# First key/value pieces loaded in halves, two more K/V steps ahead of x, and a weight split moved into the router's chain

## The chip, the cores and the metric

The kernel runs on one core of a Trainium2 chip. The metric is device time in microseconds (us) of one execution. TensorE (PE) does the matrix products, VectorE (DVE), ScalarE (ACT) and GpSimd (POOL) the rest, and SyncE (SP) issues most DMA transfers.

## The reference, cut to what matters

```python
# x: 2 x 32 x 512, ctx: 2 x 512 x 512
x = x + fake_quant(layernorm(x)) @ fake_quant(ctx)          # "mix"
x = x + attention(layernorm(x), 32 heads of 16)             # "ln1", "heads", "soft1", "pv1"
x = x + experts(layernorm(x), 16 experts, 2 of 4 groups, top 2, plus a shared one)   # "ln2", "route", "ffn1".."ffn4"
q = rmsnorm(layernorm(x) @ Wq.T)                            # 32 heads of 128; "ln3", "q0"
k, v = rmsnorm(ctx @ Wk.T), ctx @ Wv.T                      # 8 heads of 128 each: the K/V work
x = x + softmax(q @ k.T / sqrt(128) + mask) @ v @ Wo.T      # 16 units (8 K/V heads x 2 batches)
x = x + attention2(...);  x = x + ffn2(...)                 # short tail
```

The keys and values of the fourth line do not depend on x. They are the largest piece of matrix work, and the kernel spreads them over all the stages before their use.

## The kernel before, in words

Every engine runs its own list of instructions in the order written; engines meet at semaphores (`wait_ge`, `then_inc`). No planner is at work: the order is written out by hand.

**K/V work.** 32 units (`u`), each 128 rows of the context times 512 columns of a weight, in four weights ("parts") of eight units. Part 0 is a value weight, parts 1 and 2 are key weights, part 3 a value weight; units 8 to 23 are keys. A unit is four quarters (`kc`), so there are 128 quarters; a quarter is three matmuls, because both operands are cut into a high and a low half: high·high, high·low, low·high. Quarters 0 to 15 go through `kc` for units 0 to 3 together, and from quarter 16 on four quarters in a row make one unit. So units 4, 5, ... end at quarters 19, 23, ..., and unit u ends at quarter 4u+3. The table `FILL` (L61) says how many quarters PE does in each stage; `fill(name)` (L372) does them while PE would wait for another engine. ACT, DVE and POOL have an `evac(name)` at a place of their own lists for the units that end in that stage.

**Draining a unit.** For a key unit ACT copies it out (L1150) and sums squares in four pieces (L1158), POOL makes the scale (L1353, L1357), and DVE scales and turns it (L793, L798). DVE does this one unit late: when unit u ends it handles unit u-1. After units 4, 18 and 21 (`ACT_SPLIT_AFTER`, L149) ACT also makes the high half of the next piece of weight, and DVE the low half (`DVE_SPLIT_AFTER`).

**Splitting.** A piece of context or weight is loaded raw (`load_raw`, L292). ACT copies it into the high half (L1174, `high_done`), DVE subtracts to give the low half (L809, `low_done`). `wait_low(engine, i)` waits until i+1 low halves are made.

**Start.** PE first runs 101 dummy products of 44 columns (L417, `warm("first", ...)` at L445), then `first_products` (L400): for units 0 to 3 at `kc` 0 the four high·high, four low·high and four high·low products. Stages "start2" and "start3" follow, and then PE waits for the quantized x (`xq_ready`, L451). DVE makes xq between its splits of pieces 0 to 7 and of pieces 8 to 11; these last four are the second batch's context, which unit 4 needs at quarters 16 to 19 (L390).

**Layer norms.** In "ln2" and "ln3" PE fills, turns the normalised x (`turn_xn`, L422), does one more quarter ("ln2b", "ln3b") and then waits for `xT_ready`, which ACT gives with `copy_xT` (L1179). On ACT that copy stands behind `evac("ln2")` or `evac("ln3")` and ahead of `evac("ln2b")` or `evac("ln3b")`.

**Router.** DVE adds the bias (L934), ACT takes the exponential (L1235), DVE picks groups and experts (L938 to L966), then adds the bias to the first experts (`inner(0)`, L972) and makes the low halves of the third weight (pieces 14 and 15, L990). PE meanwhile runs the first expert products (L540), the quarters of "ffn1", more expert products, the shared one (L554), and waits at L557 until `inner(0)` has emptied bank 3.

**Cross-attention start.** PE does scores (L674), DVE takes scores off the bank with the mask and a row maximum (L1045), ACT takes the exponential (L1306), DVE divides by the sum (L1052, L1053), PE turns (L684), ACT copies (L1315), PE multiplies by the values (L693).

Of the kernel before, what the change touches and what calls it, by code (L numbers as in the profile page):

```python
# [23 lines left out]
P = 128  # L24
# [36 lines left out]
FILL = [("start", 4), ("start2", 4), ("start3", 6), ("quant", 4), ("quant2", 10), ("mix", 7), ("mix2", 1), ("ln1", 1), ("heads", 3), ("soft1", 7), ("pv1", 3),  # L61
        ("ln2", 11), ("ln2b", 1), ("route", 0), ("ffn1", 2), ("ffn2", 0), ("ffn3", 3), ("ffn4", 2), ("ln3", 6), ("ln3b", 1), ("q0", 5), ("rest", 43), ("last", 4)]
# [21 lines left out]
raw_in8 raw_in9 raw_in10 raw_in11 raw_in12 raw_in13 raw_in14 raw_in15 raw_in16 raw_in17 mask_in  # L84
x_up late_in ag_in last_in0 last_in1 row_means mean_step x_summed l1w_in0 l1w_in1 l1w_in2 l1w_in3 l1w_in4 out_done
slot0 slot1 slot2 slot3 slot4 slot5 item_used high_done low_done
# [4 lines left out]
router_done lg_ready re_done gate_ready gateT_psum gateT_ready  # L91
# [10 lines left out]
def build(nc, x_d, cst_d, fb_d, rw_d, ctx_d, kv_d, items_d, mask_d, late_d, ag_d, l1w_d, out_d):  # L102
    with ExitStack() as ctx:
# [46 lines left out]
        DVE_SPLIT_AFTER = {18: (16,), 21: (17,)}  # L150
# [123 lines left out]
        def wait_low(eng, i):  # L274

            eng.wait_ge(s["low_done"], i + 1)
# [5 lines left out]
        def _(sp):  # L282
# [9 lines left out]
            def load_raw(i):  # L292
                if i in ACT_LOADS:
                    return
                key, lo, n = PIECES[i]
                if key == ("w", 2):
                    wait_low(sp, 11)
# [17 lines left out]
            for i in range(8):  # L315
                load_raw(i)
            sp.dma_start(x[:, :], x_d).then_inc(s["x_in"], 16)
            sp.dma_start(cst[:, :], cst_d).then_inc(s["cst_in"], 16)
            for b in range(B):
                sp.dma_start(ctxn[:, 4 * b:4 * b + 4, :], ctx_d[:, 4 * b:4 * b + 4, :]).then_inc(s[f"ctx_in{b}"], 16)  # L320
                if b == 0:
                    for i in range(8, 12):
                        load_raw(i)
            load_raw(12)
            load_raw(13)
# [4 lines left out]
            for i in range(4, 9):  # L330
                load_item(i)
                if i == 6:
                    load_raw(14)
                    load_raw(15)
# [4 lines left out]
            load_raw(16)  # L339
            load_raw(17)  # L340
# [30 lines left out]
        def _(pe):  # L371
            def fill(name):  # L372
# [4 lines left out]
                for n in range(n0, n1):  # L377
# [9 lines left out]
                    if u == 0:  # L387
                        wait_low(pe, 2 * kc + 1)
                    if u == 4:
                        wait_low(pe, 8 + kc)  # L390
                    if kc == 0 and tile == 0 and part:
                        wait_low(pe, 11 + 2 * part)
                    hi, lo = (v[:, 512 * kc:512 * kc + 512] for v in hi_lo["w", part])
                    chi, clo = (v[:, 512 * kc + P * c:512 * kc + P * c + P] for v in hi_lo["c", b])
                    for q, (a, w) in enumerate(((chi, hi), (chi, lo), (clo, hi))):
                        mm = pe.matmul(unit_bank(u), a, w, start=(kc == 0 and q == 0), stop=(kc == KC - 1 and q == 2))  # L396
# [3 lines left out]
            def first_products():  # L400
# [7 lines left out]
                for c in range(4):  # L408
                    pe.matmul(unit_bank(c), clo[:, P * c:P * c + P], whi, start=False, stop=False)
                wait_low(pe, 1)  # L410
                for c in range(4):
                    pe.matmul(unit_bank(c), chi[:, P * c:P * c + P], wlo, start=False, stop=False)
# [32 lines left out]
            warm("first", 7, kn[:, 0, 0:256].bitcast(BF16), 44)  # L445
# [330 lines left out]
        def _(dve):  # L776
# [27 lines left out]
            def split(i):  # L804

                key, lo, n = PIECES[i]
                dve.wait_ge(s["high_done"], i + 1)
# [51 lines left out]
            for i in range(8):  # L859
                split(i)  # L860
# [21 lines left out]
            for i in range(8, 12):  # L882
                split(i)
            for b in range(B):
# [5 lines left out]
                split(12 + b)  # L890
# [49 lines left out]
            link(dve.tensor_reduce(gm, score.rearrange("p (g e) -> p g e", g=GROUPS), AX_X, ALU.max))  # L940
# [47 lines left out]
            evac("route")  # L988
            inner(0)
            split(14)  # L990
            split(15)
# [47 lines left out]

            for u in range(NU + 2):  # L1040
                if u < NU:
# [7 lines left out]
                if u >= 1 and u <= NU:  # L1049
                    v = u - 1  # L1050
                    dve.wait_ge(s["pexp_done"], v + 1)
                    link(dve.reciprocal(prc[:, v:v + 1], psm[:, v:v + 1]))  # L1052
                    dve.tensor_scalar(pb[v % 3], pb[v % 3], prc[:, v:v + 1], None, ALU.mult).then_inc(s["pn_ready"], 1)  # L1053
# [84 lines left out]
        def _(act):  # L1138
# [49 lines left out]
            for i in range(8):  # L1188
                split(i)
# [8 lines left out]
            for i in range(8, 12):  # L1198
                split(i)
# [5 lines left out]
            split(12)  # L1205
# [30 lines left out]
            split(14)  # L1236
            split(15)
# [239 lines left out]
```

## Time and profile before

| what | us |
|---|---|
| three runs | 233.86, 232.63, 232.36 |
| median | 232.63 |
| the profiled execution, its own time | 234.1 |
| span of its instructions | 232.3 |
| PE busy | 225.2 (97%) |
| DVE busy | 129.9 (56%) |
| ACT busy | 106.5 (46%) |
| POOL busy | 29.4 (13%) |
| mean DMA rate over the span | 246 GB/s |

The span runs from the first instruction to the last. The profiled execution's own time is 1.8 us more than that span and 1.5 us more than the median of the three runs. A busy PE is not always a fast one: products are pipelined, and how far apart they start tells the speed.

### The profile page before, as it was taken

To read this page: it belongs to the slowest core of one execution; us is meant where nothing else is said; L and a number is where in the kernel's file an instruction comes from. 1 tells how busy PE (TensorE), PEld (TensorE's weight loads), DVE (VectorE), ACT (ScalarE), POOL (GpSimd) and SP (SyncE) were. 2 spreads that over 40 slices of the span, in tenths; PEclk is the share of its full clock that TensorE was granted. 3 is DMA by queue.
4 is the path that set the end of the run, shared out by engine and by line. 5 is a ranking of instruction groups with operands and counts; after the bars stand their busy time and mean duration, and the time that the engine had idled before them with its cause. 6 is when DMAs were issued, how large, how long until landed. Compare 5 with 4: busy or idle time off the path is not lost.

```text
span 232.3 us, 4489 instructions
## 1 busy us (share of the span) xinstructions
PE 225.2 (97%) x1729; PEld 151.7 (65%) x1729; DVE 129.9 (56%) x347; ACT 106.5 (46%) x304; POOL 29.4 (13%) x49
## 2 busy tenths in 40 slices
PE   6999999999999999999999999999999999999993
PEld 6787776786745356653368888856776767756561
DVE  1789762885879751275355860027645535157852
ACT  4659514644774204073349832236674658202210
POOL 1000002042520100133322620000000000010000
PEclk9999999999999999999999999999999999999999
DMA  6999994952969999998996333409969990032000
GB/s 213 354 403 420 420 377 148 412 221 60 365 235 403 358 425 427 423 418 289 418 320 139 91 92 86 94 2 322 198 213 418 427 385 32 0 100 85 6 3 23
DMA packets 21830, 57.07 MB, mean 246 GB/s; under 512 B 2288, under 2 KB 13936, under 8 KB 16816
## 3 DMA queue, kind: packets, MB, share of 16 engines
q1 hardware_dynamic: 21296, 55.92, 66.8%
q10 hardware_dynamic: 512, 0.85, 1.0%
q8 instruction: 14, 0.23, 0.4%
q14 instruction: 8, 0.07, 0.1%
HBM read 52.44 MB, written 0.13 MB: 226 GB/s over the span
## 4 chain that ended last, share of the span: by engine, by line
PE 88%; DVE 4%; ACT 2%; issue 2%; DMA 2%; POOL 1%; DVEq 0%; POOLq 0%; ACTq 0%
PE ps L396 34%; PE ps L693 6%; PE ps L628 6%; PE ps L540 6%; PE ps L674 6%; PE ps L648 5%; PE ps L440 4%; PE ps L590 3%; PE ps L684 3%; PE ps L417 2%; DMA kT<-in_kv 2%; PE ps L661 2%; PE ps L618 1%; POOL sc L1357 1%; PE ps L406 1%
## 5 line engine op out<-in xcount | busy, mean ns | idle before, releaser
L396 PE MATMUL ps<-wsp,cts 128*128 128x512 f32 x372 | 89.5, 395 | 0.0
L396 PEld LDWEIGHTS ps<-wsp,cts 128*128 128x128 f32 x372 | 68.7, 188 | 17.0 <-issue 2.1
L1045 DVE CUSTOM_DVE_ANT_0 r<-ps,xnw 128x512 f32<-128x512 f32 x16 | 11.1, 691 | 34.0 <-PE ps L674 34.0
L1158 ACT ACTIVATE ksq<-kn 128x128 f32<-128x128 f32 x64 | 19.0, 298 | 0.5
L1306 ACT ACTIVATE r<-r,sc 128x512 f32<-128x512 f32 x16 | 11.6, 723 | 16.1 <-DVE sc L1045 16.1
L1163 ACT ACTIVATE V<-ps 128x512 f32<-128x512 f32 x16 | 9.3, 595 | 20.2 <-PE ps L396 20.2
L693 PE MATMUL ps<-r,V 128*128 128x128 f32 x128 | 17.0, 277 | 0.1
L1357 POOL TENSOR_TENSOR sc<-sc 128x4 f32<-128x4 f32 x16 | 16.7, 1043 | 1.3
L793 DVE TENSOR_SCALAR kn<-kn,sc 128x128 f32<-128x128 f32 x64 | 13.8, 279 | 5.2 <-POOL sc L1357 5.1
L674 PE MATMUL ps<-kT,r 128*128 128x512 f32 x32 | 16.5, 602 | 0.0
L693 PEld LDWEIGHTS ps<-r,V 128*128 128x128 f32 x128 | 15.5, 192 | 0.5 <-ACT r L1315 0.5
L1150 ACT ACTIVATE kn<-ps 128x512 f32<-128x512 f32 x16 | 9.5, 594 | 12.7 <-PE ps L396 12.6
L798 DVE STREAM_TRANSPOSE kT<-kn 128x512 f32<-128x512 f32 x12 | 13.3, 1110 | 0.4
L684 PEld LDWEIGHTS ps<-cst,r 128*128 128x128 f32 x64 | 7.8, 141 | 8.8 <-issue 4.6
L628 PE MATMUL ps<-ring,xT 128*64 128x512 f32 x56 | 12.7, 597 | 0.0
L1383 POOL TENSOR_TENSOR sc<-sc 128x1 f32<-128x1 f32 x2 | 1.1, 554 | 88.0 <-DVE sc L841 88.0
L1158 ACT ACTIVATION_READ_ACCUMULATOR ksq<-kn 128x1 f32 x64 | 11.9, 187 | 0.0
L1353 POOL TENSOR_SCALAR sc<-sc 128x4 f32<-128x4 f32 x16 | 4.1, 254 | 58.4 <-ACT ksq L1158 58.4
L540 PE MATMUL ps<-ring,xT 128*64 128x512 f32 x48 | 11.1, 596 | 0.0
L648 PE MATMUL ps<-ring,lastw 128*64 128x256 f32 x96 | 11.0, 382 | 0.0
L684 PE MATMUL ps<-cst,r 128*128 128x128 f32 x64 | 9.8, 275 | 0.5 <-DVE r L1053 0.4
L1315 ACT ACTIVATE r<-ps 128x512 f32<-128x512 f32 x16 | 9.3, 579 | 2.2 <-PE ps L684 2.1
(230 smaller groups left out, 294.4 us busy)
## 6 DMA issues: line engine op xcount, KB each, us to landing
ring<-in_items SPq DMA_DIRECT2D x28, 1024.0 KB, 9.0
lastw<-in_l1w SPq DMA_DIRECT2D x5, 1024.0 KB, 12.3
V<-in_items SPq DMA_DIRECT2D x4, 1024.0 KB, 8.9
kT<-kT SPq DMA_DIRECT2D x48, 64.0 KB, 2.0
kT<-in_kv SPq DMA_DIRECT2D x9, 256.0 KB, 8.0
V<-in_ctx SPq DMA_DIRECT2D x2, 1024.0 KB, 11.0
kT<-in_kv SPq DMA_DIRECT2D x4, 512.0 KB, 9.8
lastw<-in_items SPq DMA_DIRECT2D x2, 1024.0 KB, 8.0
```

What stands on the lines that cost most here:

```text
L396: mm = pe.matmul(unit_bank(u), a, w, start=(kc == 0 and q == 0), stop=(kc == KC - 1 and q == 2))
L540: mm = pe.matmul(ps[T * h:T * h + T, n, :], xT[:, 2 * a + k, :], w[:, k, h, :], start=(a == 0 and k == 0), stop=(a == 1 and k == 1))
L628: mm = pe.matmul(ps[T * h:T * h + T, (3, 4, 6, 7)[m], :], xT[:, 2 * a + k, :], w[:, k, h, :], start=(a == 0 and k == 0), stop=(a == 1 and ...
L648: mm = pe.matmul(halves(7)[h], otx[:, GH * g + j, :], w[:, j, 256 * h:256 * h + 256], start=(g == 0 and j == 0), stop=(g == KVH - 3 and j ...
L674: pe.matmul(bank(SBANKS[k % 3]), qTx[:, g, b, :], kT[:, g, b, :], start=True, stop=True).then_inc(s["sx_done"], 1)
L684: mm = pe.transpose(ps[:, (2, 5)[u % 2], P * j:P * j + P], pb[u % 3][:, P * j:P * j + P], ident)
L693: mm = pe.matmul(ps[:, 3 + u % 2, 0:P], V[:, g // 4, 4 * b + j, HD * (g % 4):HD * (g % 4) + HD], ptb[u % 2][:, P * j:P * j + P], start=(j ...
L793: ins = dve.tensor_scalar(cols, cols, rk[v % 2][:, g:g + 1], None, ALU.mult)
L798: dve.transpose(k_blocks[v // 4].rearrange("p g (j r c) -> p c g j r", c=4, r=S)[:, v % 4], kn[:, v % 3, :].rearrange("p (g j r) -> p g j ...
L1158: ins = act.activation(ksq[:, head], kn[:, k % 3, head], ACT.Square, scale=float(HD ** -0.5), accum_out=kms[k % 2][:, g:g + 1])
L1306: act.activation(pb[u % 3], pb[u % 3], ACT.Exp, bias=pmx[:, u:u + 1], scale=-1.0, accum_out=psm[:, u:u + 1]).then_inc(s["pexp_done"], 1)
L1357: pool.tensor_tensor(rk[k % 2], kms[k % 2], nhalf, ALU.pow).then_inc(s["rk_ready"], 1)
```

## The change

Piece numbers rise by two, because the first pieces of context ("c") and weight ("w") are each cut into two halves of 256 columns. ACT makes the high halves of the two context halves, DVE now makes those of the two weight halves with a copy. The first products become eight of 256 columns, then the same four and four of 512. The dummies have 46 columns in place of 44. "start3" has 8 quarters (6), "quant" 2 (4), "quant2" 12 (10), "rest" 41 (43), so that every stage from "quant2" to "q0" does quarters with numbers that are two higher. DVE's split of the first half of the third weight stands inside the router's chain, that of the second half ahead of `inner(0)`. In the cross-attention DVE divides unit 0 ahead of its step on unit 1's scores.

```diff
-FILL = [("start", 4), ("start2", 4), ("start3", 6), ("quant", 4), ("quant2", 10), ("mix", 7), ... ("rest", 43), ("last", 4)]
+FILL = [("start", 4), ("start2", 4), ("start3", 8), ("quant", 2), ("quant2", 12), ("mix", 7), ... ("rest", 41), ("last", 4)]
...
-        PIECES = [((name, 0), 512 * kc, 512) for kc in range(KC) for name in "cw"]
+        PIECES = [((name, 0), 256 * h, 256) for name in "cw" for h in range(2)]
+        PIECES += [((name, 0), 512 * kc, 512) for kc in range(1, KC) for name in "cw"]
...
-        ACT_LOADS = (1, 3, 5)
-        ACT_SPLIT_AFTER = {4: (13,), 18: (16,), 21: (17,)}
+        ACT_LOADS = (2, 3, 5)
+        ACT_SPLIT_AFTER = {4: (15,), 18: (18,), 21: (19,)}
...
-            for i in range(8):
+            for i in range(10):
                 load_raw(i)                                   # SP, ahead of x
...
-                        wait_low(pe, 2 * kc + 1)
+                        wait_low(pe, 2 * kc + 3)
                     if u == 4:
-                        wait_low(pe, 8 + kc)
-                    if kc == 0 and tile == 0 and part:
-                        wait_low(pe, 11 + 2 * part)
+                        wait_low(pe, 10 + kc)
+                    if kc % 2 == 0 and tile == 0 and part:
+                        wait_low(pe, 12 + 2 * part + kc // 2)
...
-                pe.wait_ge(s["high_done"], 2)
-                for c in range(4):
-                    pe.matmul(unit_bank(c), chi[:, P * c:P * c + P], whi, start=True, stop=False)
-                wait_low(pe, 0)
+                for h in range(2):
+                    pe.wait_ge(s["w_first"], h + 1)
+                    for c in range(4):
+                        if h == 0 and c % 2 == 0:
+                            pe.wait_ge(s["high_done"], c // 2 + 1)
+                        pe.matmul(unit_bank(c)[:, 256 * h:256 * h + 256], chi[:, P * c:P * c + P], whi[:, 256 * h:256 * h + 256],
+                                  start=(h == 0), stop=False, skip_group_check=True)
...
-            warm("first", 7, kn[:, 0, 0:256].bitcast(BF16), 44)
+            warm("first", 7, kn[:, 0, 0:256].bitcast(BF16), 46)
...
-            for i in range(8):
+            for i in range(2, 4):                             # DVE: high halves of the weight
+                key, lo, n = PIECES[i]
+                dve.wait_ge(s[f"raw_in{i}"], 16)
+                dve.tensor_copy(hi_lo[key][0][:, lo:lo + n], raw[key][:, lo:lo + n]).then_inc(s["w_first"], 1)
+            for key in (("c", 0), ("w", 0)):                  # DVE: low halves of the first 512 columns
+                ...
+            for i in range(4, 10):
                 split(i)
...
-            link(dve.tensor_reduce(gm, score.rearrange("p (g e) -> p g e", g=GROUPS), AX_X, ALU.max))
+            dve.tensor_reduce(gm, score.rearrange("p (g e) -> p g e", g=GROUPS), AX_X, ALU.max).then_inc(s["gm_ready"], 1)
+            split(16)
+            dve.wait_ge(s["gm_ready"], 1)
...
             evac("route")
+            split(17)
             inner(0)
-            split(14)
-            split(15)
             evac("ffn1")
...
             for u in range(NU + 2):
+                if u == 1:
+                    scale_rows(0)
                 if u < NU:
                     ...                                       # L1042 to L1046
-                if u >= 1 and u <= NU:
-                    v = u - 1
-                    ...                                       # L1051 to L1053
+                if u >= 2 and u <= NU:
+                    scale_rows(u - 1)
...
-            for i in range(8):
+            for i in (0, 1, 4, 5, 6, 7, 8, 9):                # ACT
                 split(i)
...
-            split(14)
-            split(15)
+            split(16)                                         # ACT, after L1235: the same pieces, renumbered
+            split(17)
```

## Rows read from the trace of the kernel before

**Rows 1.** The page: engines' busy time, PE's granted clock and DMA rate in 40 slices.
```profile
PE 225.2 (97%) x1729; PEld 151.7 (65%) x1729; DVE 129.9 (56%) x347; ACT 106.5 (46%) x304; POOL 29.4 (13%) x49
...
PEclk9999999999999999999999999999999999999999
...
GB/s 213 354 403 420 420 377 148 412 221 60 365 235 403 358 425 427 423 418 289 418 320 139 91 92 86 94 2 322 198 213 418 427 385 32 0 100 85 6 3 23
```

**Rows 2.** Waits of PE: who for whom, us in total, times, longest.
```profile
PE ps L406 <- ACT wsp L1174: 0.8, 1, 0.8
...
PE ps L528 <- ACT xT L1179: 0.3, 1, 0.3
```

**Rows 3.** Timeline, all engines, the first 20 us: start, duration, what, [idle before].
```profile
0.73 2.32 SPq L300 DMA_DIRECT2D kT<-in_kv  x5
...
1.18 3.88 PE L417 MATMUL ps<-kn 128*128 128x44 bf16 x101 [1.18 <-DVE kn L856]
...
4.62 0.63 ACT L1174 ACTIVATE cts<-kT 128x512 fp32r<-128x512 f32 x1 [0.99 <-DMA kT<-in_kv]
...
5.83 2.08 PE L406 MATMUL ps<-wsp,cts 128*128 128x512 f32 x4 [0.76 <-ACT wsp L1174]
...
10.90 7.00 PE L396 MATMUL ps<-wsp,cts 128*128 128x512 f32 x30
...
17.60 2.50 DVE L809 TENSOR_TENSOR cts<-kT,cts 128x512 fp32r<-128x512 f32 x4
```

**Rows 4.** Timeline of PE, 12 to 66 us.
```profile
18.05 9.84 PE L396 MATMUL ps<-wsp,cts 128*128 128x512 f32 x42
...
64.91 0.65 PE L528 MATMUL ps<-rw_t,xT 128*64 128x16 f32 x16 [0.30 <-ACT xT L1179]
```

**Rows 5.** Timeline of ACT, 57 to 70 us.
```profile
59.96 0.60 ACT L1150 ACTIVATE kn<-ps 128x512 f32<-128x512 f32 x1 [0.81 <-PE ps L396]
...
62.68 0.60 ACT L1150 ACTIVATE kn<-ps 128x512 f32<-128x512 f32 x1 [0.81 <-PE ps L396]
```

**Rows 6.** Timeline of DVE, 58 to 78 us.
```profile
64.26 1.10 DVE L798 STREAM_TRANSPOSE kT<-kn 128x512 f32<-128x512 f32 x1
65.60 0.17 DVE L934 TENSOR_TENSOR sc<-ps,cst 128x16 f32<-128x16 f32 x1 [0.25 <-PE ps L528]
...
66.92 0.17 DVE L940 TENSOR_REDUCE sc<-sc 128x4 f32<-128x16 f32 x1
...
71.83 0.69 DVE L972 TENSOR_TENSOR r<-ps,r 128x512 f32<-128x512 f32 x1
72.44 2.35 DVE L809 TENSOR_TENSOR wsp<-kT,wsp 128x1024 fp32r<-128x1024 f32 x2
```

**Rows 7.** Timeline of PE, 62 to 126 us.
```profile
68.96 1.66 PE L396 MATMUL ps<-wsp,cts 128*128 128x512 f32 x6
...
75.78 3.60 PE L540 MATMUL ps<-ring,xT 128*64 128x512 f32 x16
...
96.75 4.39 PE L396 MATMUL ps<-wsp,cts 128*128 128x512 f32 x18
...
102.35 7.09 PE L628 MATMUL ps<-ring,xT 128*64 128x512 f32 x32
```

**Rows 8.** Timeline of ACT, 96 to 106 us.
```profile
101.56 0.39 ACT L1179 ACTIVATE xT<-ps 128x256 f32<-128x256 f32 x1 [0.52 <-PE ps L426]
102.46 0.60 ACT L1150 ACTIVATE kn<-ps 128x512 f32<-128x512 f32 x1 [0.51 <-PE ps L396]
...
104.28 1.04 ACT L1174 ACTIVATE wsp<-V 128x1024 fp32r<-128x1024 f32 x1
```

**Rows 9.** Timeline of PE, 150 to 162 us.
```profile
157.48 0.66 PE L684 MATMUL ps<-cst,r 128*128 128x128 f32 x4 [0.44 <-DVE r L1053]
...
159.42 1.16 PE L693 MATMUL ps<-r,V 128*128 128x128 f32 x8
```

**Rows 10.** Timeline of DVE, 152 to 160 us.
```profile
157.34 0.68 DVE L1045 CUSTOM_DVE_ANT_0 r<-ps,xnw 128x512 f32<-128x512 f32 x1
```

More of the change, by code:

```diff
@@ L57 @@
 ITEMS = 34
-FILL = [("start", 4), ("start2", 4), ("start3", 6), ("quant", 4), ("quant2", 10), ("mix", 7), ("mix2", 1), ("ln1", 1), ("heads", 3), ("soft1", 7), ("pv1", 3),
-        ("ln2", 11), ("ln2b", 1), ("route", 0), ("ffn1", 2), ("ffn2", 0), ("ffn3", 3), ("ffn4", 2), ("ln3", 6), ("ln3b", 1), ("q0", 5), ("rest", 43), ("last", 4)]
+FILL = [("start", 4), ("start2", 4), ("start3", 8), ("quant", 2), ("quant2", 12), ("mix", 7), ("mix2", 1), ("ln1", 1), ("heads", 3), ("soft1", 7), ("pv1", 3),
+        ("ln2", 11), ("ln2b", 1), ("route", 0), ("ffn1", 2), ("ffn2", 0), ("ffn3", 3), ("ffn4", 2), ("ln3", 6), ("ln3b", 1), ("q0", 5), ("rest", 41), ("last", 4)]
 WARM = [("first", 101), ("norm4", 5), ("turn4", 3), ("soft2", 9), ("pv2", 1), ("lo", 3), ("move", 2), ("norm5", 5), ("turn5", 3), ("rank", 2)]
@@ L321, in _ @@
                 if b == 0:
-                    for i in range(8, 12):
+                    for i in range(10, 14):
                         load_raw(i)
-            load_raw(12)
-            load_raw(13)
+            load_raw(14)
+            load_raw(15)
             load_item(0)
@@ L332, in _ @@
                 if i == 6:
-                    load_raw(14)
-                    load_raw(15)
+                    load_raw(16)
+                    load_raw(17)
                 if i == 8:
@@ L395, in fill @@
                     for q, (a, w) in enumerate(((chi, hi), (chi, lo), (clo, hi))):
-                        mm = pe.matmul(unit_bank(u), a, w, start=(kc == 0 and q == 0), stop=(kc == KC - 1 and q == 2))
+                        mm = pe.matmul(unit_bank(u), a, w, start=(kc == 0 and q == 0), stop=(kc == KC - 1 and q == 2),
+                                       skip_group_check=(u < 4))
                     if kc == KC - 1:
@@ L403, in first_products @@
                 chi, clo = (v[:, 0:512] for v in hi_lo["c", 0])
[L404 to L409 removed]
+                for h in range(2):
[5 more added lines that the diff above has]
+                                  start=(h == 0), stop=False, skip_group_check=True)
                 wait_low(pe, 1)
                 for c in range(4):
[L412 removed]
+                    pe.matmul(unit_bank(c), clo[:, P * c:P * c + P], whi, start=False, stop=False, skip_group_check=True)
+                wait_low(pe, 3)
+                for c in range(4):
+                    pe.matmul(unit_bank(c), chi[:, P * c:P * c + P], wlo, start=False, stop=False, skip_group_check=True)
             def warm(name, n, src=None, width=512):
@@ L858, in _ @@
             dve.memset(onesb, 1.0).then_inc(s["const_ready"], 1)
-            for i in range(8):
+            for i in range(2, 4):
[3 more added lines that the diff above has]
+            for key in (("c", 0), ("w", 0)):
+                if key[0] == "c":
+                    dve.wait_ge(s["high_done"], 2)
+                else:
+                    dve.wait_ge(s["w_first"], 2)
+                hi, low = hi_lo[key]
+                dve.tensor_tensor(low[:, 0:512], raw[key][:, 0:512], hi[:, 0:512].bitcast(F32),
+                                  ALU.subtract).then_inc(s["low_done"], 2)
+            for i in range(4, 10):
                 split(i)
@@ L881, in _ @@
             link(dve.tensor_scalar(row, row, off2[0:T, :], None, ALU.mult))
-            for i in range(8, 12):
+            for i in range(10, 14):
                 split(i)
@@ L889, in _ @@
                                   ALU.add, ALU.subtract).then_inc(s["q2_ready"], 1)
-                split(12 + b)
+                split(14 + b)
             dve.wait_ge(s["mix_done"], 1)
@@ L1197, in _ @@
             affine(0)
-            for i in range(8, 12):
+            for i in range(10, 14):
                 split(i)
@@ L1204, in _ @@
             evac("quant")
-            split(12)
+            split(14)
             affine(1)
```

23 lines of the change are left out of this document (12 added, 11 removed).

## The prediction

> **What bounds the kernel now.** I read the page first: PE is busy 97% of the span [rows 1], so time is saved only where PE waits, or runs slowly, or where work is taken away. No K/V work is taken away; all 128 quarters stay. Then the waits of PE: few, and short [rows 2]. One, 0.8 us, stands ahead of the first real products, and one, 0.3 us, ahead of the router's. The timeline of the start comes next: the reader is to see 101 dummies until 5.06 us, a gap, and twelve products from 5.83 to 10.90 [rows 3], which is 0.42 us each. From 18.05 on 42 products take 9.84 us, 0.234 each [rows 4]. 512 columns in 0.42 us is the 1.2 GHz level, in 0.23 the 2.4 GHz one. The page shows full clock in all 40 slices [rows 1]; for the start the spacing is the better witness. A quarter is three products, 0.70 us.
>
> Last I read the timelines of ACT and DVE around "ln2", the router and "ln3" [rows 5, 6, 8]. They matter because the added quarters shift which unit ends in which stage, and ACT and DVE work in the order written.
>
> **The change part by part**, against the profiled span of 232.3.
>
> *Dummies and first products.* 101 dummies take 3.88 us at 44 columns [rows 3]; at 46 I scale to 4.06, so the real products start at about 5.1, when the last dummy's start is past. The halves must be there by then. Whole, the first context piece was in at 4.6 and its high half made at 5.25 [rows 3]. Half a piece can't land later for its size, and its copy takes at most the same 0.63; the weight's copy on DVE isn't in the trace, and I bound it by nothing and by the 0.69 of a 512-column subtraction (four that start one behind the other in 2.50 us, [rows 3]). I take half of each, 0.3 us, since the columns are half. So the first two products are ready at 5.1, the rest in time, and PE has no gap. Before, PE lost 0.76 us there [rows 3], which at slow clock is 1.8 products; later that saves 1.8 x 0.234 = 0.4 us. The eight products of 256 columns cost what four of 512 did, or up to 0.2 us more for four more weight loads.
>
> *The clock.* Before, the products came fast only from 10.7 or so, after PE had stood still and then worked without a gap from 5.83. Now PE works without a gap from 1.18. I expect the 2.4 GHz level sooner. Each us sooner saves 1 - 0.234/0.42 = 0.45 us. The bounds are 0 (no sooner) and 5 us sooner.
>
> *What limits the lead.* PE can't use all of it. Unit 4 needs the low halves of the second context, and DVE makes them only after its chain on x: the first starts at 17.60 [rows 3] and is done at 18.3. Before, quarter 16 came two quarters after 18.05, at 19.45. DVE's chain waits for x and the constants, not for PE, so quarter 16 now starts no sooner than 18.3: **lead at most 1.1 us**. It is reached if the clock rises 1.5 us sooner, (1.1 - 0.4)/0.45, and I take **-1.1**. The two quarters moved from "rest" to "start3" fill the time until then; they are 1.4 us there and 1.4 us less later, zero in the sum. Bounds of this term: -0.4 and -1.1.
>
> *"ln2".* Unit u ends at quarter 4u+3. "ln2" did quarters 50 to 60 and now does 52 to 62, so unit 14 ends with its eighth quarter in place of its tenth. ACT's drain of it, 1.82 us (the same drain is 102.46 to 104.28 in [rows 8]), started at 62.68 [rows 5] and held up `copy_xT(2)`; now it starts at 61.3 and ends at 63.1. PE's wait at L528 goes [rows 4]: **-0.3**.
>
> *"ln2b" and the router.* "ln2b" now does quarter 63, the end of unit 15, and so DVE turns unit 14's key ahead of the router's sums. From the start of unit 13's drain, 59.96 [rows 5], to the end of its turning, 65.36 [rows 6], it took 5.4 us through ACT, POOL and DVE; unit 14's runs from 61.3 to 66.7. L934 moves from 65.60 to 66.7, and the group maxima, done at 67.09 before [rows 6], to 68.2. ACT's exponential moves to 67.1 to 67.4, since unit 15's drain is over at about 66.5, and its high half of piece 16, 1.04 us [rows 8], to 68.5. DVE's low half takes half of 2.35 [rows 6], to **69.7**. "ffn1" now does quarters 64 and 65, the first of the third weight, and waits for just that. PE gets there at 68.96 [rows 7] less 0.3: a wait of **+1.1**. Bounds: nothing (if the turning fits into DVE's idle time ahead of 65.60) and 1.6.
>
> *`inner(0)`.* From the maxima to L972 DVE needed 71.83 - 67.09 = 4.7 us [rows 6]. Now 69.7 + 4.7 + 1.2 for piece 17 + 0.7 = 76.3. PE waits for it at L557, which it reached at 75.78 [rows 7], and now at 76.6. No wait, but the cover is 0.3 us; each us that DVE is later beyond that costs one.
>
> *"ln3".* Quarters 71 to 76 in place of 69 to 74. Unit 18 ended in "ln3b", and its drain came behind `copy_xT(3)`, at 102.46 [rows 8]. It now ends with the fifth quarter of "ln3", at 96.75 [rows 7] + 15 x 0.234 + 0.2 = 100.5, and stands ahead of the copy: 1.82 us of drain, then ACT's 1.04 us split [rows 8], which is tied to unit 18, to 103.4. The copy, 0.39, ends at 103.75. PE went on at 102.35 [rows 7]: **+1.4**. Bounds 1.1 and 1.6.
>
> *Cross-attention start.* PE waited 0.44 for DVE to divide unit 0 [rows 9], which stood behind the scores of unit 1. Done first, it leaves DVE free for unit 2 when PE has its scores, at 157.48 - 0.44 = 157.04, not at 157.34 [rows 10]; ACT's copy, which L693 at 159.42 [rows 9] waits for, comes that much sooner: **-0.3**, between 0 and -0.6.
>
> Sum: -1.1 - 0.3 + 1.1 + 1.4 - 0.3 = **+0.8**. The span becomes 233.1, the profiled execution's 234.1 becomes 234.9, and the median of the three runs, 232.63, becomes **233.4**.
>
> **The rivals.** *A, the two waits are hidden* (DVE and ACT find time that I don't see): -1.1 - 0.3 - 0.3 = -1.7, 230.9. For it: DVE is busy 56% and ACT 46% [rows 1]. Against it: the order is written out, and the 0.3 us at L528 shows PE paying for just such a drain.
>
> *B, the clock rises no sooner*: the lead is 0.4 and the sum +1.5, 234.1. Against it: the gap at 5.06 is the only one. The Trainium skill, "DMA: Bandwidth & Descriptors", section "Bandwidth", has a rule that speaks for B and against halves: batch transfers to 1 MiB or more to get three quarters of the peak rate. By that rule alone a half of 128 KB would land hardly sooner than a whole of 256, the first products would start later than 5.1, and the total would go from the forecast towards B's. No row of before has such a half.
>
> *C, x comes later.* SP issues two more transfers ahead of x, 0.46 us each [rows 3], and its own queue now carries 1,536 KB ahead of x in place of 1,280 (ACT's carries 512, not 768): another 0.7 us at the 354 GB/s of the second slice [rows 1]. If all 1.6 us came through, DVE's chain on x and so quarter 16 would be at 19.9, a loss of 0.5 in place of a lead of 1.1: +2.4, 235.0. Against it: both queues share the transfer rate, which was busy long before x was issued, and the bytes ahead of x are the same. It costs from the first tenth on, and decides for "slower" from 1.5 us.
>
> **How the numbers follow.** The forecast has a chance of 0.61, A 0.16, B 0.13, C 0.10. The range reaches from 231.7 (one of the two waits hidden) to 234.9 (B with its waits at their upper bounds, or half of C); it leaves out A in full and the worst of C. The runs shown are 1.5 us apart, and the lead is measured against one execution of them, which is in the range too. About 1%, 2.3 us, is what a measurement can tell from no change here. Faster by that needs A and more lead than 1.1: 0.06. Slower needs most of C, or both waits well above their size: 0.12. Within: 0.82.
>
> **What would show it.** In the new trace: no gap between dummies and products; products 0.23 apart from before 9 us; PE idle ahead of quarter 16, with DVE's low half at about 18.3 as the releaser; no wait at L528; a PE wait of about 1.1 us in "ffn1" on DVE's split, and of 1.4 ahead of the query products on ACT's copy; no wait at the bank of `inner(0)`; the wait ahead of the first turn gone. It is wrong if "ffn1" or "ln3" shows no wait, or if quarter 16 starts well before 18 us.

## The result, and the profile after

On the same chip, beside four runs of the kernel before with a median of 233.09 us, the changed kernel took 235.69, 237.27, 234.94 and 237.18: median **236.44 us**, 1.0136 of before with a 95% interval of 1.0102 to 1.0169. It is slower by over 1%, and above the range. Repeated twice beside the experiments it had 1.0155 (1.0107 to 1.0203) and 1.0100 (1.0069 to 1.0130). The profiled execution took 235.69 with a span of 233.9, against 234.1 and 232.3. So the two profiles differ by 1.6, and the medians by 3.35 (by 3.8 from the 232.63 of the prediction); that difference has to be explained too.

The page: busy time, the DMA rate in 40 slices, and packets.

```profile
PE 223.3 (95%) x1728; PEld 151.2 (65%) x1733; DVE 130.1 (56%) x349; ACT 106.1 (45%) x304; POOL 29.8 (13%) x49
...
GB/s 188 331 406 416 426 353 163 399 266 39 343 275 338 352 404 426 426 419 251 394 386 186 64 99 78 101 34 284 216 160 419 422 385 96 3 87 95 6 3 22
DMA packets 22118, 57.07 MB, mean 244 GB/s; under 512 B 2320, under 2 KB 14480, under 8 KB 17104
```

PE is busy 1.9 us less in a span that is 1.6 longer [rows 1]: it waits more. The first two slices moved 188 and 331 GB/s, against 213 and 354. The waits of PE say where:

```profile
PE ps L397 <- DVE wsp L815: 2.0, 2, 1.3
PE ps L634 <- ACT xT L1203: 1.3, 1, 1.3
PE ps L423 <- DVE kn L862: 1.2, 1, 1.2
...
PE ps L397 <- DVE cts L815: 0.6, 1, 0.6
```

The wait ahead of the first products and the one at the router [rows 2] are gone. In their place stand 2.0 for low halves of the weight, 1.3 for `copy_xT(3)` and 0.6 for the low half of the second context. The 1.2 at L423 is the wait for the first memset, 1.18 before too. The start, on PE's timeline:

```profile
5.06 1.99 PE L411 MATMUL ps<-wsp,cts 128*128 128x256 f32 x8
6.89 1.09 PE L415 MATMUL ps<-wsp,cts 128*128 128x512 f32 x4
7.82 1.09 PE L418 MATMUL ps<-wsp,cts 128*128 128x512 f32 x4
9.67 8.50 PE L397 MATMUL ps<-wsp,cts 128*128 128x512 f32 x36 [0.76 <-DVE wsp L815]
18.10 0.29 PE L462 MATMUL ps<-r 64*128 64x64 bf16 x4
18.99 9.80 PE L397 MATMUL ps<-wsp,cts 128*128 128x512 f32 x42 [0.61 <-DVE cts L815]
28.72 1.05 PE L471 MATMUL ps<-ring,r 128*32 128x512 bf16 x16
```

No gap is left ahead of the first products, and from 6.89 on 512 columns start 0.23 apart, the 2.4 GHz level; before, that came at about 10.7 [rows 3]. Then two waits that were not there: 0.76 at 9.67, where the second pieces of context and weight come late (in at 7.33 and 8.23, before at 5.78 and 6.12), and 0.61 at 18.99. Those 42 products are quarter 16 and on. VectorE's timeline shows what they waited for:

```profile
11.86 0.69 DVE L815 TENSOR_TENSOR wsp<-kT,wsp 128x512 fp32r<-128x512 f32 x1
12.47 0.18 DVE L881 CAST r<-cst 64x64 bf16<-64x64 f32 x1
...
18.25 2.50 DVE L815 TENSOR_TENSOR cts<-kT,cts 128x512 fp32r<-128x512 f32 x4
```

The same four stood at 17.60 [rows 3]: x's chain on VectorE, which begins at L881, is 0.65 us later. x itself was issued at 4.00 in place of 3.09 and landed at 11.87 in place of 11.19. Its transfer with the time from issue to landing, before and after:

```profile
xw<-in_x SPq DMA_DIRECT2D x1, 128.0 KB, 8.1
```

```profile
xw<-in_x SPq DMA_DIRECT2D x1, 128.0 KB, 7.9
```

The late stages, on the timelines of PE, ScalarE and VectorE (the profile gives a view for each engine; PE first):

```profile
70.85 1.38 PE L397 MATMUL ps<-wsp,cts 128*128 128x512 f32 x5 [1.28 <-DVE wsp L815]
...
105.50 2.80 PE L634 MATMUL ps<-ring,xT 128*64 128x512 f32 x12 [1.25 <-ACT xT L1203]
...
158.67 0.60 PE L690 MATMUL ps<-cst,r 128*128 128x128 f32 x4
...
160.96 1.16 PE L699 MATMUL ps<-r,V 128*128 128x128 f32 x8
```

```profile
68.41 1.99 ACT L1198 ACTIVATE wsp<-kT 128x1024 fp32r<-128x1024 f32 x2
...
104.14 1.04 ACT L1198 ACTIVATE wsp<-V 128x1024 fp32r<-128x1024 f32 x1
105.09 0.36 ACT L1203 ACTIVATE xT<-ps 128x256 f32<-128x256 f32 x1
```

```profile
69.01 0.17 DVE L958 TENSOR_REDUCE sc<-sc 128x4 f32<-128x16 f32 x1
69.48 1.22 DVE L815 TENSOR_TENSOR wsp<-kT,wsp 128x1024 fp32r<-128x1024 f32 x1 [0.30 <-ACT wsp L1198]
```

Read across: the low half of the third weight ends at 70.7 and PE goes on at 70.85; the split of the last weight's first half, from 104.14 on, stands ahead of `copy_xT(3)`, and PE goes on at 105.50, 3.15 later than before [rows 7]. The turn at L690 waits for nothing (0.44 before). PE is 1.19 later than before there and 1.54 later at L699 [rows 9].

### The profile page after: what moved, and what is told of

Its sections match the earlier page's. It is cut to its first block, busy times and chain, and to the rows that moved or that the text cites. A ratio compares the mean times of both kernels' runs of the same rounds, so it can differ in the third digit from the quotient of the medians.

```text
span 233.9 us, 4499 instructions
## 1 busy us (share of the span) xinstructions
PE 223.3 (95%) x1728; PEld 151.2 (65%) x1733; DVE 130.1 (56%) x349; ACT 106.1 (45%) x304; POOL 29.8 (13%) x49
## 2 busy tenths in 40 slices
DMA packets 22118, 57.07 MB, mean 244 GB/s; under 512 B 2320, under 2 KB 14480, under 8 KB 17104
## 4 chain that ended last, share of the span: by engine, by line
PE 78%; DVE 8%; ACT 3%; DMA 3%; issue 3%; POOL 2%; SPq 1%; POOLq 0%; DVEq 0%; ACTq 0%
PE ps L397 29%; PE ps L699 6%; PE ps L634 6%; PE ps L680 6%; PE ps L654 5%; PE ps L546 5%; PE ps L446 4%; DMA kT<-in_kv 3%; PE ps L596 3%; PE ps L690 2%; PE ps L423 2%; PE ps L667 2%; ACT wsp L1198 1%; SPq L301 1%; PE ps L624 1%
## 5 line engine op out<-in xcount | busy, mean ns | idle before, releaser
L699 PE MATMUL ps<-r,V 128*128 128x128 f32 x128 | 17.0, 277 | 0.1
L699 PEld LDWEIGHTS ps<-r,V 128*128 128x128 f32 x128 | 15.5, 192 | 0.6 <-ACT r L1339 0.6
L690 PEld LDWEIGHTS ps<-cst,r 128*128 128x128 f32 x64 | 7.8, 141 | 8.4 <-issue 5.1
L690 PE MATMUL ps<-cst,r 128*128 128x128 f32 x64 | 9.8, 275 | 0.2
```

The costliest lines, as they stand in the source:

```text
L690: mm = pe.transpose(ps[:, (2, 5)[u % 2], P * j:P * j + P], pb[u % 3][:, P * j:P * j + P], ident)
L699: mm = pe.matmul(ps[:, 3 + u % 2, 0:P], V[:, g // 4, 4 * b + j, HD * (g % 4):HD * (g % 4) + HD], ptb[u % 2][:, P * j:P * j + P], start=(j ...
```

## The experiments

All are timed in five rounds beside the kernel before. First the two pieces that the change falls into.

**e1, the changed kernel again.**

> The changed kernel once more, for a second profile and the spread of its runs. If the added time is the two late waits (ffn1, ln3) and a chain on x that starts when the first pieces are in, the profile shows PE waits of about 1.3 us at each of the two places again, and the runs differ by when the last of the first ten pieces lands: a run that is 1.5 us longer has quarter 16 that much later. If the spread comes from the clock, a longer run has the same landing times and slow products (0.42 us) for longer. Time 235.0 to 237.3.

Measured: 236.62 (234.82 to 237.7), 1.0155; span 234.3. Waits: 1.21 at 9.27, 1.37 at quarter 16 (19.31), 1.28 in "ffn1", 1.25 in "ln3". The late waits repeat to 0.01; the start varies. That every longer run has a later quarter 16 is not shown by this: only one of the six was traced.

**e2, the old numbering of the later stages.**

```diff
-("quant2", 12) ... ("rest", 41)
+("quant2", 10) ... ("rest", 43)
```

> The changed kernel, but with the two added quarters taken from quant2 instead of rest, so that every stage from mix on does the same quarters as before. Theory 1 (the cost is the shift of unit ends: waits in ffn1 and ln3): both waits are gone, PE's wait at L528 of 0.3 us comes back, and the time is 2.2 us below the changed kernel, about 0.5 to 1 us below before. Theory 2 (the cost is the new start): the time stays within 0.7 us of the changed kernel.

Measured: 232.85 (232.37 to 233.8), 1.0002 (0.9981 to 1.0023); span 231.0. PE's waits:

```profile
PE ps L423 <- DVE kn L862: 1.2, 1, 1.2
PE ps L397 <- DVE wsp L815: 0.6, 1, 0.6
PE ps L397 <- DVE cts L815: 0.6, 1, 0.6
...
PE ps L534 <- ACT xT L1203: 0.3, 1, 0.3
```

Both late waits are gone, and the 0.3 at the router is back. Theory 1 is right on the waits and not on the sizes: 3.8 below e1 in place of 2.2, and the same as before in place of 0.5 to 1 below it. Without the two quarters' worth of numbering the change is no slower than before, and no faster. From quarter 16 to the end takes 212.75 here, 214.91, 214.96 and 214.94 in three profiles of the changed kernel: 2.2 us.

**e3, the new start alone** (the kernel before with the halves, their copies, products and dummies; its `FILL`, router and division).

> Before with the new start alone (halves on two engines, 46 columns): FILL, the router's chain and the cross-attention are those of before. Theory 1: no wait in ffn1 and ln3, quarter 16 limited by the chain on x, time between before minus 0.6 and before plus 0.3. Theory 2 (the halves make the later pieces and x land later, by more than PE's lead): slower than before by 1 us or more, with quarter 16 later than 19.5 us.

Measured: 233.51 (232.56 to 234.9), 1.0022 (0.9999 to 1.0045). No gain; 0.8 over before is more than theory 1 allowed and less than theory 2. The profiled execution was the longest of the twelve, 234.9. In it x landed at 12.01, and PE waited 2.09 us for the second pieces, until 9.86. Busy time by stretch (length, PE busy, granted clock, DMA share, GB/s):

```profile
8.00:10.00 2.00, 0.14 (x1) 1.00 1.09 278
11.00:14.00 3.00, 3.00 (x9) 0.50 1.00 387
14.00:18.00 4.00, 4.00 (x19) 0.96 1.04 410
```

PE was busy 0.14 of the 2 us from 8 to 10; from 11 to 14 it was busy throughout, at a granted clock of 0.50, the 1.2 GHz level, with nine products in 3 us, 0.42 to 0.43 apart from 11.26 to 14.24. A start that begins sooner but runs dry can lose the clock again, as this one did.

**e4, the old start with the rest of the change** (whole pieces, 44 columns; new `FILL`, router and division).

> Before's start with all the rest of the change (FILL shift, router, division first). Theory 1: quarter 16 comes at 19.4 as before, then -0.3 at L528, +1.2 in ffn1, +1.3 in ln3, -0.3 at the cross-attention: 1.9 us slower than before. Theory 2: within 0.5 us of before.

Measured: 235.74 (235.53 to 236.01), 1.0117 (1.0088 to 1.0146); waits of 1.30 in "ffn1" and 1.25 in "ln3", none at quarter 16, which starts at 18.97. The two waits don't need the new start.

**e5, the kernel before again.**

> The kernel before, unchanged, for a second profile. Theory 1 (the profiled execution that the prediction read, 234.1, was one of this kernel's longer ones, and its start made it so: clock risen at 10.64, quarter 16 on TensorE at 19.45): another execution's span differs from 232.3 by as much as its quarter 16 differs from 19.45, all else equal to 0.2; typical would be a span of 230.8 with quarter 16 near 18.0 and the granted clock risen some 3 us sooner. Rival: the spread comes from a later stage, and quarter 16 stands at 19.4 in this one too. Median 232.7.

Measured: 233.02 (231.96 to 234.39), 1.0001; span 231.3. The start on PE's timeline:

```profile
5.79 1.20 PE L406 MATMUL ps<-wsp,cts 128*128 128x512 f32 x4 [0.72 <-ACT wsp L1174]
6.83 1.08 PE L409 MATMUL ps<-wsp,cts 128*128 128x512 f32 x4
7.75 1.08 PE L412 MATMUL ps<-wsp,cts 128*128 128x512 f32 x4
8.66 6.96 PE L396 MATMUL ps<-wsp,cts 128*128 128x512 f32 x30
15.87 0.29 PE L456 MATMUL ps<-r 64*128 64x64 bf16 x4 [0.25 <-DVE r L876]
```

The same program, after the same gap, now has its products 0.22 to 0.34 apart from the first one on; in the profile that the prediction read they were 0.42 apart until 10.7 [rows 3]. Quarter 16 starts at 17.74, 1.8 sooner than there. The last wait of PE ends 1.70 sooner too, but the span is only 0.96 shorter: 0.74 went behind that. Theory 1 holds for the start, and the end has a spread of its own: this execution took 233.14.

**e6, the two late waits taken away.**

```diff
 # ScalarE: split(16) ahead of the exponential; VectorE: split(16) ahead of the wait for it
+            split(16)
             act.wait_ge(s["lg_ready"], 2)
...
+            split(16)
             dve.wait_ge(s["re_done"], 1)
...
-ACT_SPLIT_AFTER = {4: (15,), 18: (18,), 21: (19,)}
+ACT_SPLIT_AFTER = {4: (15,), 19: (18,), 21: (19,)}      # the same for VectorE
```

> The changed kernel with two moves: the halves of piece 16 are made ahead of the router's exponential (ScalarE) and of its reciprocal (VectorE), and those of piece 18 behind unit 19 in place of unit 18. Theory 1 (late in the kernel only the waits of 1.28 in ffn1 and 1.25 in ln3 cost time): both fall under 0.4, 1.9 to 2.5 less than the changed kernel, median 234.1 to 234.7. Rival (something else of the two steps' shift costs the other 1.3 us by which the changed kernel's median lay above the kernel with the old numbering, 236.6 against 232.85, less its two waits): then the same. If those 1.3 us were only the draw of the start, 232.8 to 233.4. Rival 2 (the late halves reappear as another wait, in inner(0) or at unit 24): 236 or more.

Measured: 234.0 (232.98 to 235.67), 1.0045 (1.0016 to 1.0074). On PE's timeline:

```profile
20.16 4.14 PE L397 MATMUL ps<-wsp,cts 128*128 128x512 f32 x17 [1.57 <-DVE cts L815]
...
70.99 1.40 PE L397 MATMUL ps<-wsp,cts 128*128 128x512 f32 x5 [0.24 <-DVE wsp L815]
...
105.00 5.37 PE L634 MATMUL ps<-ring,xT 128*64 128x512 f32 x24 [0.31 <-ACT xT L1203]
```

1.28 became 0.24 and 1.25 became 0.31, and nothing took their place: 213.27 from quarter 16 to the end. The median lies just under theory 1's 234.1 to 234.7. That is the order of the work on ScalarE and VectorE, as theory 1 has it. In this execution x landed only at 13.03, and quarter 16 came at 20.16.

**e7 and e8, x and the constants issued ahead of the last two pieces**, in both numberings.

```diff
-            for i in range(10):
+            for i in range(8):
                 load_raw(i)
             # x, cst
+            load_raw(8); load_raw(9)
...
# VectorE: split(8) and split(9) moved into x's chain, where it waits for GpSimd
```

> The changed kernel with x and the constants issued on SP ahead of the last two of the ten pieces (8 and 9) and with VectorE's low halves of 8 and 9 moved into the gap of x's chain that waits for GpSimd. Theory 1 (x's landing, two issues and 256 KB later than before, put off quarter 16, the failed term of the prediction): x lands about 1 us sooner (10.9 in place of 11.9 to 12.3), quarter 16's low half starts at 17.4 to 17.6 in place of 18.25 to 18.56, TensorE's wait there falls from 0.61 and 1.37 to under 0.3, and the time by 0.5 to 1.2, median 235.4 to 236.1. Rival (ScalarE's high half, behind the context's affine, is ready no sooner than 17.4 to 18, and binds): 0 to 0.4 gained, 236.2 to 236.6. Rival 2 (pieces 8 and 9 now come too late): a wait on TensorE at the fourth quarter, near 15, and no gain.

> The same on the changed kernel whose second quant stage has 10 steps and whose rest has 43, so that the later stages are numbered as before (232.85 alone). Theory 1: 0.4 to 0.8 less, median 232.0 to 232.4, ratio to the kernel before 0.995 to 0.999, no wait over 0.6 behind quarter 16. Rival: 232.8, ratio 1.000.

Measured: 235.23 (234.36 to 236.75), 1.0088 (1.0056 to 1.0119), and 232.86 (231.73 to 235.67), 0.9994 (0.9969 to 1.0020). In e7's profile, of its longest execution, x landed at 10.79 but the constants at 12.48 and the two pieces at 13.16 and 13.83: quarter 16 at 19.98, later than before the move. In e8's they came at 10.13, 10.81, 11.48 and 12.15, and the wait at quarter 16 went, but PE waited 1.43 for the second pieces instead. Reordering moved the wait about; theory 1 got none of its gain in e8. In e7 the median is 1.4 under e1's, but not by theory 1's mechanism, and it is the same as the 235.30 of the unchanged kernel in e15 below.

**e9, e10 and e11, extra work late in the kernel.**

```diff
+            for _ in range(10):        # 5 in e10
+                pe.matmul(bank(4), cst..., cst..., start=True, stop=True)
             expert_in(I_W2A, 4)
```

> The changed kernel with the old numbering of the later stages (232.85 alone), and ten extra 512-column matmuls on TensorE ahead of the second expert weight's product, whose result is overwritten: they lengthen the path there by 2.2 to 2.3 us (0.22 to 0.23 each at the full clock) without a wait and without touching the start. Theory 1 (median and profile go together: what a late stage costs in the profile it costs in the median): 235.0 to 235.2. Rival (a kernel longer in its late part also starts later in most of its executions, as the changed kernel seems to: 3.8 between the medians where the late stages differ by 2.2): 236.0 to 236.6.

> The same with five extra matmuls, 1.1 us. Theory 1: 233.9 to 234.1. Rival: 234.7 or more, or a value that does not lie between 232.85 and that of ten.

> The kernel before with the same ten extra matmuls, 2.2 to 2.3 us. Theory 1: 234.9 to 235.1. Rival: 235.7 or more (the kernel before with the shifted numbering had 235.74 where its late stages are 2.0 longer).

Measured: 235.21, 234.33 and 235.14; 1.0092 (1.0060 to 1.0125), 1.0049 (1.0029 to 1.0070) and 1.0086 (1.0056 to 1.0116). Ten cost 2.4 over e2's 232.85 and 2.2 over before, 232.92 beside them; five cost 1.5. The medians are those of theory 1 to 0.04, or 0.2 above it for five: what a late stage costs in the profile it costs in the median, and a kernel longer in its late part does not start later for that.

**e12, the old start with the old numbering.** (e4 with "quant2" 10 and "rest" 43.)

> The start of the kernel before (whole first pieces), the changed split of the start's steps (8 ahead of x's turn, 2 behind) but the old numbering of the later stages, and the first division ahead of the score drain. Theory 1 (the halves cost the start 0.8 in the median, as between the two kernels with the shifted numbering, 236.6 and 235.74, and between the two with the old split, 233.5 and 232.7): 232.85 - 0.85 = 232.0, ratio to before 0.996 to 0.999, and x lands at 10.4 to 11.2. Rival (the halves cost nothing and the difference is the draw): 232.7 to 232.9, ratio 1.000.

Measured: 233.47 (231.86 to 233.84), 1.0002 (0.9978 to 1.0026). The rival is nearer. Its profile has products 0.43 apart until about 9.8 and quarter 16 at 18.96; four of its twelve executions lie at 231.9 to 232.5, eight at 233.4 to 233.9.

**e13, e14 and e15, quarter 16 taken out of x's chain.**

```diff
+            load_raw(10)               # SP: ahead of the first context transfer
             # ctx 0, pieces 11 to 13, ctx 1
...
-            for i in (0, 1, 4, 5, 6, 7, 8, 9):
+            for i in (0, 1, 4, 5, 6, 7, 8, 9, 10):      # ScalarE; on VectorE inside x's chain
```

> The changed kernel with piece 10 (quarter 16's) issued ahead of the first context transfer, its high half made ahead of the context's affine on ScalarE and its low half in the gap of x's chain that waits for GpSimd. Theory 1 (quarter 16 stands behind x's chain, and the chain's lateness is the lost lead and the spread): piece 10 lands at 12.5 to 13.5, TensorE's wait at quarter 16 (0.61, 1.37, 1.49 seen) falls under 0.2 there, quarter 16 starts at 17.9 to 18.2 in place of 18.99 and 19.31, and the time falls by 0.8 to 1.7, median 234.7 to 235.5; the two waits of 1.28 and 1.25 stay. Rival (the lost time of the start lies elsewhere, in the rise of the clock or in the first context's affine, which comes later): quarter 17 or the mix waits in its place, and the median stays within 0.4 of the changed kernel's.

> The same with the old numbering of the later stages. Theory 1: quarter 16 at 17.9 to 18.2 in place of 18.24, so 0.2 to 0.8 less than 232.85, median 232.1 to 232.6, ratio to before 0.995 to 0.999, and 2.1 to 2.5 below run 13. Rival: 232.8 to 233.2, and 3 or more below run 13.

> The changed kernel, unchanged, beside runs 13 and 14. Theory 1: 236.0 to 236.8 again, waits of 1.28 and 1.25 late, and x landed at 11.8 to 13. Rival (the 3.8 was a draw of those hours): 235.0 to 235.4, 2.2 to 2.5 above 232.85.

Measured: 234.99 (1.0078, 1.0050 to 1.0107), 232.68 (0.9988, 0.9965 to 1.0010), and 235.30 for the changed kernel beside them. It is 2.45 above e2's 232.85: the rival of e15. The 3.8 of e1 was a draw. In the two traced executions it was how late x came: x landed at 12.25 in e1 and at 10.95 here, and of the 1.19 between them 1.17 lie ahead of quarter 16. With quarter 16 freed its wait is gone in both, but e13's profiled execution, the longest of its seven, waits at x's turn and at quarter 17:

```profile
19.05 0.29 PE L463 MATMUL ps<-r 64*128 64x64 bf16 x4 [0.60 <-DVE r L897]
19.27 0.96 PE L398 MATMUL ps<-wsp,cts 128*128 128x512 f32 x3
20.92 3.27 PE L398 MATMUL ps<-wsp,cts 128*128 128x512 f32 x13 [0.69 <-DVE cts L816]
```

x had landed at 13.54. The next low half stands behind the same chain, so the gain is 0.3 and 0.2, against 0.8 to 1.7 and 0.2 to 0.8 expected, and neither is clear of the spread.

**e16 and e17, only the gap closed**: 20 more dummies, whole pieces, on the kernel before and on e12.

```diff
-WARM = [("first", 101), ...
+WARM = [("first", 121), ...
```

> The kernel before with 121 dummy matmuls in place of 101 ahead of the first products (0.04 us each, so until 5.83, when the whole first pieces are ready). Theory 1 (without the gap the clock has risen by the first products, and quarter 16 stands 7.1 to 7.2 behind x's landing, near 17.7 to 18.2): the group at 233.4 to 234 goes, all executions at 232.0 to 233.0, median 232.2 to 232.5, ratio 0.997 to 0.999. Rival (the clock's rise doesn't hang on the gap): two groups as before, median 232.7, and a profile may show a rise at 9 or later again.

> The same 20 dummies on the kernel with whole first pieces, the changed split of the start's steps, the old numbering of the later stages and the first division ahead of the score drain (233.47 alone, most of its executions at 233.4 to 233.8). Theory 1: most executions at 231.8 to 232.6, median 232.2, ratio to before 0.996 to 0.999, the least of all kernels here. Rival: 233.2 to 233.6 as without them.

Measured: **232.68** (232.15 to 233.22), 0.9978 (0.9960 to 0.9996), and **232.56** (231.79 to 232.91), 0.9972 (0.9954 to 0.9990). No execution lies above 233.22, where before beside them reaches 234.11. e16's median is 0.2 above theory 1's range. e17's start on PE's timeline:

```profile
5.83 1.21 PE L406 MATMUL ps<-wsp,cts 128*128 128x512 f32 x4
6.88 1.09 PE L409 MATMUL ps<-wsp,cts 128*128 128x512 f32 x4
7.80 1.08 PE L412 MATMUL ps<-wsp,cts 128*128 128x512 f32 x4
8.72 8.32 PE L396 MATMUL ps<-wsp,cts 128*128 128x512 f32 x36
16.98 0.29 PE L456 MATMUL ps<-r 64*128 64x64 bf16 x4
18.08 6.19 PE L396 MATMUL ps<-wsp,cts 128*128 128x512 f32 x26 [0.81 <-DVE cts L809]
```

No gap at 5.06, the 2.4 GHz spacing at once, and then quarter 16 waits for x's chain, as with halves. These two have the lowest ratios here, 0.2 to 0.3% under before; e14's interval overlaps theirs. Closing the gap takes one number, and no halves.

**e18, five transfers on SP ahead of x again, with halves** (e2 with `ACT_LOADS = (2, 3, 5, 7, 9)`).

> The changed kernel with the old numbering of the later stages (232.85), and with ScalarE issuing five of the ten pieces (2, 3, 5, 7, 9) in place of three, SP five in place of seven. Theory 1 (SP's two more issues ahead of x put off x and the context behind it, and so thin the traffic): x is issued at 3.1 to 3.3, lands at 10.5 to 11.2, the rate from 4 to 11 us is above 350 GB/s, quarter 16 at 17.7 to 18.4, median 232.2 to 232.6. Rival (the halves themselves slow the transfers behind them): x issued early lands at 11.5 or later all the same, the rate stays under 330, and the median at 232.7 or more.

Measured: 234.08 (232.59 to 235.71), 1.0021 (0.9994 to 1.0049). SP issued x at 3.05 in place of 4.00, yet it landed at 12.06. The stretch from 4 to 11 us (busy times, granted clock, DMA share, GB/s), of the kernel before, of the changed kernel, and of e18:

```profile
4.00:11.00 7.00, 6.24 (x43) 5.02 (x40) 4.38 (x7) 4.52 (x8) 0.00 (x0) 1.00 1.07 361
```

```profile
4.00:11.00 7.00, 6.24 (x55) 5.30 (x52) 4.18 (x7) 3.41 (x6) 0.00 (x0) 1.00 0.97 306
```

```profile
4.00:11.00 7.00, 6.45 (x59) 5.32 (x56) 4.18 (x7) 3.62 (x8) 0.00 (x0) 1.00 1.02 323
```

The rival holds, in one execution: x issued early lands late all the same, and the rate is 323. The transfers behind the halves run slower, whoever issues them: over seven profiles with whole pieces this stretch has 355 to 377 GB/s, over thirteen with halves 297 to 329.

## Why the prediction was wrong

**The late stages were right.** Predicted -0.3 + 1.1 + 1.4 - 0.3 = +1.9; from quarter 16 to the end it is 214.91 - 212.77 = +2.1. Term by term: the router's wait gone; 1.28 in "ffn1", by the low half at 69.48 to 70.70 (predicted: 69.7; PE came 0.9 later too, with 1.4 for the two quarters and a lead of only 0.55 ahead of it, and the chain that makes the low half was later by as much); 1.25 in "ln3", by the drain and split ahead of the copy; PE's lag behind before falls from 1.79 at the first scores (153.24, 151.45 before) to 1.54 at L699, the -0.25 that was predicted as -0.3. `inner(0)` makes no wait, as predicted. e2, e4 and e6 show that the numbering of the units makes both waits, and that neither needs the new start.

**The step that failed is the lead: "lead at most 1.1 us", taken as -1.1.** It put quarter 16 at 18.3 in place of 19.45 (19.54 in the trace), and both ends were wrong: measured against the same execution the lead was 0.55, and against a start of before whose products were fast at once it was a loss. The table has the executions in which x's transfers and chain stand as in the two kernels. "1.2 GHz" marks those in which several products in a row stood 0.42 to 0.43 apart past 8 us; in e3 the granted clock of that stretch is 0.50, for the other three the views have 1.00 and the spacing alone says it. "Behind x" is from the landing of x to quarter 16.

| execution | first pieces | x landed | quarter 16's low half starts | quarter 16 on PE | behind x | from there to the end |
|---|---|---|---|---|---|---|
| before | whole, 1.2 GHz | 11.19 | 17.60 | 19.54 | 8.35 | 212.77 |
| e12 | whole, 1.2 GHz | 10.81 | 17.05 | 18.96 | 8.15 | 212.71 |
| e4 | whole, 1.2 GHz | 10.46 | 16.95 | 18.97 | 8.51 | 214.96 |
| e5 | whole | 10.52 | 16.99 | 17.74 | 7.22 | 213.60 |
| e11 | whole | 11.05 | 17.44 | 18.19 | 7.14 | 215.13 |
| e16 | whole, 121 dummies | 10.71 | 17.12 | 17.86 | 7.15 | 212.96 |
| e17 | whole, 121 dummies | 10.93 | 17.33 | 18.08 | 7.15 | 212.69 |
| changed | halves | 11.87 | 18.25 | 18.99 | 7.12 | 214.91 |
| e1 | halves | 12.25 | 18.56 | 19.31 | 7.06 | 214.96 |
| e15 | halves | 10.95 | 17.40 | 18.14 | 7.19 | 214.94 |
| e2 | halves | 11.04 | 17.50 | 18.24 | 7.20 | 212.75 |
| e9 | halves | 12.19 | 18.59 | 19.34 | 7.15 | 214.93 |
| e10 | halves | 11.70 | 18.00 | 18.75 | 7.05 | 213.79 |
| e6 | halves | 13.03 | 19.41 | 20.16 | 7.13 | 213.27 |
| e3 | halves, 1.2 GHz | 12.01 | 18.39 | 20.23 | 8.22 | 212.88 |

*The starting point.* 19.45 was read from one execution of before, in which PE ran at the 1.2 GHz level until 10.7 and was itself late. Beside the first four experiments its executions fall into two groups, 14 at 232.03 to 232.79 and 9 at 233.39 to 234.00, with none between; in later rounds some lie between. e5's profile shows a start 1.8 sooner, with the 2.4 GHz spacing at once, and e16, which closes PE's gap, has nothing above 233.22. That the lower group is the sooner start is argued from these few profiles. With that start quarter 16 already comes 7.2 behind x, so there was no lead to win. I had set the sum against the profiled execution, 234.1 + 0.8 = 234.9, and then carried the +0.8 over to the median, 232.63, of which that execution was no example. The sum itself would have given 234.9, against 235.69 for the profiled execution after.

*The end point.* x's chain binds, as predicted, but the prediction let x land as before. With halves it lands at 11.9 on average over the eight rows above (10.95 to 13.03), with whole pieces at 10.8 over seven (10.46 to 11.19): the lead turns into a loss of 1.1 against the lower group. On one and the same chip it is alike: 12.25, 11.04 and 12.01 in e1, e2 and e3 beside 10.46 in e4, and 12.19, 11.70 and 10.95 in e9, e10 and e15 beside 11.05 and 10.81 in e11 and e12. With 2.1 for the late stages and about 232.5 for that group this gives 235.7; the changed kernel's three medians are 235.30, 236.44 and 236.62. The 0.7 to 0.9 more of two of them, and the kernel's spread, 234.8 to 237.7, are of the size of x's spread (10.95 to 13.03), but with one traced execution in each round it is not shown that x makes them.

*Rival C* was closest, with 235.0 and a tenth of the chance, but e18 speaks against its mechanism. It had SP's two extra issues, and the bytes in SP's own queue, put x off. e18 took both away, and in its one profile x, issued 0.95 sooner, landed at 12.06 against 11.04 in e2. The Trainium skill, "DMA: Bandwidth & Descriptors", section "Issuing engines are not separate DMA queues", says that an issue on another engine saves sequencer time only. e18's profile agrees. What carries C is the rate: over the first 11 us the profiles with halves moved 256 GB/s on average and those with whole pieces 284, which is 0.32 MB less, about 0.9 us at 361 GB/s.

*Rival B* was wrong about the first halves: one of context and one of weight were in at 3.43 and 3.62, where the whole pieces took 4.60 and 4.79, and the spacing was 0.23 by 6.9. All four halves were in at 4.33, though, only 0.46 before the two whole pieces. The Trainium skill, "DMA: Bandwidth & Descriptors", section "Bandwidth", has the rule that was set beside B, large transfers for a good rate. The trace goes against it for the first halves; the pieces behind them are as large as before and still came at a lower rate, which the rule does not cover. *Rival A* is refuted by 1.28 and 1.25.

**Open:** why transfers behind the halves are slower. The halves had all landed by 4.8 in every profile, and the stretch from 4 to 11 us is slower nevertheless. The loss is largest in its first microsecond, before and after (busy times, granted clock, DMA share, GB/s):

```profile
4.00:5.00 1.00, 1.00 (x30) 0.94 (x26) 0.00 (x0) 0.38 (x1) 0.00 (x0) 1.00 1.11 416
```

```profile
4.00:5.00 1.00, 1.00 (x32) 1.00 (x29) 0.60 (x2) 0.42 (x1) 0.00 (x0) 1.00 0.63 190
```

With halves this microsecond has 187 to 241 GB/s at a DMA share of 0.63 to 0.85, with whole pieces 332 to 416 at 0.95 to 1.11: the DMA engines stood partly idle. The second pieces of context and weight were both in at 7.2 to 8.7 with halves and at 6.0 to 6.1 with whole pieces, so the start is behind already there, and not first at x. Packets under 2 KB rose from 13,936 to 14,480; whether these are the cause was not tried. Nor is it settled why the spacing of 0.23 comes with the first product in some executions of before and at about 10 us in others.

## What to carry to other kernels

Before a lead is counted, ask what else the point waits for, and read the landing of that transfer in more than one execution: here x's landing set quarter 16 to within 0.2 us in the eleven profiles in which PE was not itself late. When one profiled execution lies above the median, a term measured against it must not be subtracted from the median. Where work is renumbered past stages with hand-written drains, follow each unit's end through the engines' lists: that part of the prediction held to 0.2 us, and it decided the sign.

## What was not expected of the hardware

Of four 128 KB halves the first were in 1.2 us sooner than the two 256 KB pieces (3.43 and 3.62 against 4.60 and 4.79), the last only 0.46 sooner. But the transfers behind them ran at 297 to 329 GB/s from 4 to 11 us in place of 355 to 377, and x's landing spread over 2.1 us in place of 0.7. A granted clock that had risen went back to 0.50 for 3 us after PE had waited 2.09 us in e3; shorter waits at the same place, 0.51 to 1.62 us, left it at 1.00 in the other profiles with halves.
